# A selective scan with two expert layers: the first layer's experts run per part in place of per pair, and the stages follow each other in fewer steps

## The chip, the cores and the metric

The kernel runs on one core of one Trainium2 chip. The metric is the time of one execution on the device in microseconds, as the median of several runs. The core has five engines with a queue each: TensorE (PE, its weight loads PEld), VectorE (DVE), ScalarE (ACT), GpSimd (POOL) and SyncE (SP), which here issues most transfers. They meet only through semaphores.

## The reference

Four blocks on x of 4 x 1024 tokens with 128 channels, each added to x and each behind a layer norm: a selective state-space scan (256 inner channels, 16 states), a mixture of 8 experts with the best two of each token, a gated linear attention with a decay scan, and a mixture of 8 experts with the best one and a capacity of 256 rows.

```python
# block 1: scan over time, 16 states per inner channel
def step(h, e):
    a_t, b_t, u_t, c_t = e
    h = a_t * h + b_t * u_t[..., None]
    y_t = jnp.einsum('bdn,bn->bd', h, c_t)
    return (h, y_t)
...
# block 2: top 2 of 8 experts, I = 336
w, sel = jax.lax.top_k(route, TOP_K)
w = jax.nn.softmax(w.astype(jnp.float32), axis=-1).astype(x.dtype)
cw = jnp.zeros((T, E), x.dtype).at[jnp.arange(T)[:, None], sel].add(w)
for e in range(E):
    h = x @ W1[e] + b1[e]
    a, g = jnp.split(h, 2, axis=-1)
    act = a * jax.nn.silu(g)
    out = out + cw[:, e:e + 1] * (act @ W2[e] + b2[e])
...
# block 3: running sums with decay, then a gate
running_kv = _causal_decay_scan(k * v, decay, kv_init)
running_ksum = _causal_decay_scan(k, decay, ksum_init)
den = jnp.clip(jnp.sum(q * running_ksum, axis=-1, keepdims=True), 1e-06, None)
out = q * running_kv / den
...
# block 4: rank of a token within its best expert, up to CAPACITY rows each
rank_e = jnp.cumsum(onehot, axis=0) - onehot
h = jax.nn.gelu(jnp.einsum('ech,ehi->eci', dispatch, wi), approximate=False)
expert_out = jnp.einsum('eci,eih->ech', h, wo)
```

## The kernel before

The tokens are cut into 8 parts of 512 (`H`), two of each batch. The program is one list of 257 steps, and in each step every engine has a fixed piece of each stage; a stage's offset says in which step. All orders below are the loops `for t in range(STEPS)` of the five engines.

The scan. Part b's scan takes steps 15 + 16 b to 30 + 16 b, one state per step. GpSimd makes the input products a step ahead (L554, 2 per step) and one output product a step behind (L562); ScalarE the decays (L692, 2); VectorE runs the two scans (L1148) and the other output product (L1156); TensorE adds both outputs into PSUM two steps later (`add_outputs`, L901). Rings of 3 to 6 buffers let an engine be one to three steps ahead. Part b + 1's input projections lie in the steps before its scan (L885, L941, L945, `inputs`).

The first expert layer. Offset `D_F` = 18 steps after its start a part's scan is finished (`y3`), projected, normed and routed; `slots_of_pairs` then counts, for a pair of parts (one batch), how many tiles of 128 rows each expert has, and each token's row. A pair has up to (2 x 1024 + 8 x 127) // 128 = 23 tiles (`NTL`), 92 in all. Offset `D_E` = 29 after the second part's scan start GpSimd scatters tokens by indirect DMA (L576, two in each of 8 steps), then tiles run one per step: SyncE loads the tile's expert weights (`w_s`, 336 and 168 KB) up to four tiles ahead, TensorE makes gate and up (`gate_up`, L923, bias L924), ScalarE the silu (L777), VectorE the product one step later (L1270, `act_s`). Every 4 tiles (`GRP`) the outputs are made (L987, L989) and stored; GpSimd gathers each part's rows (L591), and `combine` adds them (L1281). TensorE's up half waits for the product of the tile before, since both use one bank.

ScalarE's exponentials and its silu need different tables, so `tables` issues a table load (L663) at each change: two in a step that has a tile.

Attention starts at `D_C` = 93 steps after a part's scan and takes 18 steps, the last layer's routing at `D_G` = 115 and takes 12; for the last part both are 5 steps sooner. So the scan ends in step 142, the tiles of the four pairs run in steps 74-96, 106-128, 138-160 and 170-192, attention of part 7 begins in step 215. The routing ends in 4 indirect DMAs (L616). When all parts are dispatched, the last layer's 8 experts run (L1061, L1084, L1071) and GpSimd scatters the results (L640).

TensorE fills two side banks in turn with everything else (`side_fills` gives the order, `make` the work); `fill` waits until the bank's last content was read, so that the order of the fills is also an order of waits.

## Time and profile before

| | us |
|---|---|
| median of 3 runs | 1208.23 |
| lowest, highest | 1206.52, 1210.28 |
| profiled execution, time | 1212.52 |
| its span | 1210.7 |
| mean granted clock of TensorE | 0.83 |
| moved by all transfers | 155.28 MB |

The table's last four lines are of one profiled execution; its span, 1210.7 us, is 1.8 us less than its time. Busy time is the union of an engine's instructions, and a matmul's end is modelled. In the trace a scan step is one pair of L1148, so the first scan of each part bounds the windows below: 50.7, 120.5, 200.5, 288.2, 383.5, 489.1, 593.0 and 714.5 us, and the last scan step starts at about 826 us.

### The profile page before, as it was taken

What the parts mean: (1) busy time and instruction counts of PE and PEld (TensorE: products, weight loads), DVE (VectorE), ACT (ScalarE), POOL (GpSimd) and SP (SyncE); (2) the same over time, 40 slices, a digit from 0 to 9 for tenths busy, and PEclk for the clock granted to TensorE, in tenths of its full rate; (3) what the DMA queues carried; (4) which work ended last, traced back from release to release, by engine and by line L of the source; (5) the groups of instructions that cost most, each with busy time, mean ns of one, the idle gap of its engine ahead of it and who ended that gap; (6) DMA issues with size and microseconds to landing.
All of it is one profiled execution on the core that took longest, in us unless ns stands there. A gap on an engine that the chain in (4) does not pass through costs nothing.

```text
span 1210.7 us, 14691 instructions
## 1 busy us (share of the span) xinstructions
PE 863.0 (71%) x4024; PEld 570.7 (47%) x4024; DVE 834.3 (69%) x1871; ACT 648.6 (54%) x1041; POOL 708.1 (58%) x618
## 2 busy tenths in 40 slices
PE   4286785864688998787789977578687878634354
PEld 2032331321346765444556654256586878423254
DVE  3487969976866867878887889996555555566611
ACT  1467364472288888549578863353653454423331
POOL 3587868759865656887747577774127411442123
PEclk9699888885988998899889987688887898756577
DMA  8645435336534666645346556333765455100021
GB/s 275 115 114 129 117 82 130 104 89 166 120 114 113 200 184 191 200 115 157 104 136 182 155 167 181 76 104 99 235 187 152 136 153 158 42 22 12 19 63 31
DMA packets 135378, 155.28 MB, mean 128 GB/s; under 512 B 16069, under 2 KB 85822, under 8 KB 135168
## 3 DMA queue, kind: packets, MB, share of 16 engines
q1 hardware_dynamic: 128208, 138.83, 42.0%
q0 software_dynamic: 7088, 15.51, 4.0%
q8 instruction: 33, 0.54, 0.2%
q14 instruction: 49, 0.40, 0.1%
HBM read 134.35 MB, written 23.25 MB: 130 GB/s over the span
## 4 chain that ended last, share of the span: by engine, by line
PE 34%; DVE 23%; issue 14%; POOL 12%; ACT 9%; SPq 4%; DMA 2%; DVEq 0%; POOLq 0%; ACTq 0%
PE ps L923 8%; PE ps L901 6%; POOL ring L554 5%; PE ps L987 5%; ACT L663 4%; DVE ps L1148 4%; PE ps L941 3%; DVE ring L1148 3%; POOL ring L562 3%; ACT ps L692 2%; PE ps L924 2%; POOL token_scratch L576 2%; PE ps L885 1%; SPq L395 1%; PE ps L1084 1%
## 5 line engine op out<-in xcount | busy, mean ns | idle before, releaser
L554 POOL TENSOR_TENSOR ring<-chan,ring 128x512 f32<-128x512 f32 x256 | 322.3, 1276 | 183.3 <-DVE ps L1148 84.8
L901 PE MATMUL ps<-ring,consts_s 128*128 128x512 f32 x512 | 291.9, 699 | 85.8 <-POOL ring L562 85.5
L663 ACT ACT_TABLE_LOAD x181 | 232.2, 1283 | 68.1 <-PE ps L924 23.3
L923 PE MATMUL ps<-xgT,w_s 128*112 128x128 f32 x1104 | 209.8, 317 | 66.5 <-DVE act_s L1270 48.3
L692 ACT ACTIVATE ps<-chan,neg_a 128x512 f32<-128x512 f32 x256 | 175.8, 690 | 137.5 <-DVE ring L1156 74.4
L923 PEld LDWEIGHTS ps<-xgT,w_s 128*112 128x112 f32 x1104 | 173.3, 197 | 90.9 <-DVE act_s L1270 52.2
L901 PEld LDWEIGHTS ps<-ring,consts_s 128*128 128x128 f32 x512 | 105.7, 223 | 212.1 <-POOL ring L562 113.7
L562 POOL TENSOR_TENSOR ring<-ring 128x512 f32<-128x512 f32 x128 | 164.3, 1284 | 2.8 <-DVE ring L1148 2.5
L1270 DVE TENSOR_TENSOR act_s<-ps,sg 112x384 f32<-112x384 f32 x92 | 50.9, 553 | 122.4 <-PE ps L989 86.4
L924 PE MATMUL ps<-sel,bias_s 72*112 72x128 bf16 x552 | 129.7, 235 | 0.0
L1148 DVE TENSOR_TENSOR_SCAN ring<-ps,carry,ring 128x512 f32<-128x512 f32 x64 | 81.8, 1278 | 47.4 <-ACT ps L692 31.7
L1148 DVE TENSOR_TENSOR_SCAN ring<-ps,ring 128x512 f32<-128x512 f32 x64 | 77.9, 1217 | 43.5 <-ACT ps L692 32.5
L1156 DVE TENSOR_TENSOR ring<-ps,ring 128x512 f32<-128x512 f32 x128 | 88.5, 692 | 6.3 <-PE ps L901 2.0
L576 POOL DMA_INDIRECT token_scratch<-xn_f,slot x64 | 65.8, 1029 | 45.5 <-DVE slot L1251 29.8
L591 POOL DMA_INDIRECT got<-expert_scratch,slot x64 | 68.5, 1070 | 28.5 <-issue 17.2
L1148 DVE TENSOR_TENSOR_SCAN ps<-ps,carry,ring 128x512 f32<-128x512 f32 x64 | 81.6, 1275 | 2.9 <-ACT ps L692 2.6
L616 POOL DMA_INDIRECT dispatch_scratch<-rows,sidx x32 | 32.4, 1011 | 84.8 <-DVE sidx L1394 76.4
L1148 DVE TENSOR_TENSOR_SCAN ps<-ps,ring 128x512 f32<-128x512 f32 x64 | 77.8, 1215 | 2.2 <-ACT ps L692 2.2
L924 PEld LDWEIGHTS ps<-sel,bias_s 72*112 72x112 bf16 x552 | 78.9, 143 | 0.0
L941 PE MATMUL ps<-nT,w_tap 128*128 128x512 f32 x128 | 67.3, 677 | 15.1 <-ACT chan L735 14.4
L987 PE MATMUL ps<-w_s,act_s 112*128 112x128 f32 x552 | 76.1, 288 | 0.8 <-ACT att L793 0.8
L987 PEld LDWEIGHTS ps<-w_s,act_s 112*128 112x128 f32 x552 | 71.9, 197 | 7.9 <-issue 4.5
(246 smaller groups left out, 1242.4 us busy)
## 6 DMA issues: line engine op xcount, KB each, us to landing
ring<-bc_scratch SPq DMA_DIRECT2D x128, 512.0 KB, 5.7
w_s<-in_w SPq DMA_DIRECT2D x92, 336.0 KB, 4.0
w_s<-in_w SPq DMA_DIRECT2D x92, 168.0 KB, 5.0
xg<-token_scratch SPq DMA_DIRECT2D x20, 256.0 KB, 5.8
expert_scratch<-yo SPq DMA_DIRECT2D x20, 256.0 KB, 5.7
dispatch_scratch<-ring POOLq DMA_DIRECT2D x1, 2064.0 KB
chan<-dispatch_scratch SPq DMA_DIRECT2D x8, 258.0 KB, 2.9
res<-in_x SPq DMA_DIRECT2D x8, 256.0 KB, 13.0
```

What stands on the lines that cost most here:

```text
L554: G.tensor_tensor(bx[:, g % UR, :], dtu[:, b % 2, h, :], bc[:, m % BCR, 0, :], ALU.mult)\
L562: G.tensor_tensor(hc[:, m % CR, 0, :], hs[:, m % HR, :], bc[:, m % BCR, 1, :], ALU.mult)\
L576: G.indirect_dma_start(out=xs_dram[i % 2], out_offset=bass.IndirectOffsetOnAxis(ap=slot[:, i % 2, part, c, tt:tt + 1], axis=0), in_=xn_f[: ...
L663: S.preload_act_table_set(which)
L692: S.activation(dA[:, h, :], dt[:, b % 2, h, :], ACT.Exp, scale=neg_a[:, h, n:n + 1])\
L901: mm(yacc[:, h, :], ident, hc[:, (b * N + n) % CR, h, :], start=False, stop=(n == N - 1)).then_inc(acc_done, 1)
L923: mm(o_, w1_s[:, j % W1R, at:at + IC], tokens, start=True, stop=False)
L924: last = mm(o_, bias_s[:, at:at + IC], which, start=False, stop=True)
L941: last = mm(bank, w_tap[:, s, h * P:(h + 1) * P], nT[:, s:s + H], start=(s == 0), stop=(s == TAPS - 1))
L987: mm(o_, act_s[:, j % AR, jj * TR:(jj + 1) * TR], w2_s[:, j % W2R, jj, :], start=(jj == 0), stop=False)
L1148: V.tensor_tensor_scan(to, dA[:, h, :], bx[:, g % UR, :], before, ALU.mult, ALU.add)\
L1156: V.tensor_tensor(hc[:, m % CR, 1, :], dA[:, 1, :], bc[:, m % BCR, 1, :], ALU.mult).then_inc(hc_dve, 1)
```

## The change

`UNITS` lists one part each, so that slots, scatter, tiles and gathers belong to a part. A part has up to (2 x 512 + 8 x 127) // 128 = 15 tiles, 120 in all, in 32 groups for 24. Their steps are computed once in lists: part b's tiles run in steps 47 + 16 b to 61 + 16 b, so 90 of them during the scan (51 before) and 30 behind it. Attention of part b starts in step 72 + 16 b and takes 10 steps, the last layer's routing in step 82 + 16 b and takes 6; the program has 202 steps. The route of the first layer takes 4 steps in place of 10. The fills of attention and of the last routing now stand ahead of the others in a step, and the token scratch is zeroed in 2 transfers of 15 rows per partition in place of 4 of together 2 x 23.

```diff
-    SCAN0 = 15
-    D_F, D_E, D_C, D_G = 18, 29, 93, 115
-    TILE0 = 14
-    TILE_AT = [TILE0 + p for p in range(NTL)]
-    LOAD_AT = [TILE_AT[p - W1R] + 1 - (2 * N if p < W1R else 0) for p in range(NTL)]
-    OUTS_AT = [TILE_AT[min(GRP * g + GRP, NTL) - 1] + 2 for g in range(NG)]
-    GATHER_AT = [OUTS_AT[NG - 1] + 4, OUTS_AT[NG - 1] + 10]
-    SOONER = 5
+    UNITS = [(b,) for b in range(NB)]
+    NTL = [(2 * H * len(unit) + E * (TR - 1)) // TR for unit in UNITS]
...
+    for unit, ntl in zip(UNITS, NTL):
+        ROUTED.append(scan_at(unit[-1]) + D_F + 5)
+        first_tile = ROUTED[-1] + NT * len(unit) + 5
+        if TILE_STEP:
+            first_tile = max(first_tile, TILE_STEP[-1] + 1)
+        OUTS_STEP += [first_tile + min(m + GRP, ntl) - 1 + 2 for m in range(0, ntl, GRP)]
+        TILE_STEP += [first_tile + m for m in range(ntl)]
+        for m, b in enumerate(unit):
+            GATHER_STEP[b] = OUTS_STEP[-1] + 4 + 6 * m
+            COMBINE_STEP[b] = GATHER_STEP[b] + 5
...
+    ATT = []
+    for b in range(NB):
+        ATT.append(max([COMBINE_STEP[b]] + [at + 8 for at in ATT[-1:]]))
+    MOE = [next(m for m in range(at + 10, at + 30) if not any(a + 2 <= m + 3 < a + 4 for a in ATT)) for at in ATT]
...
-                G.dma_start(rows_of[:, 0:ED * CAP // P, :], zeros[:, :, 0:D]).then_inc(xs_zeroed, 16)
-                G.dma_start(rows_of[:, ED * CAP // P:NTL, :], zeros[:, 0:NTL - ED * CAP // P, D:2 * D])\
-                    .then_inc(xs_zeroed, 16)
+                G.dma_start(rows_of, zeros[:, 0:MOST, 0:D]).then_inc(xs_zeroed, 16)
...
 def side_fills(t):
-            for b, k in parts_at(t, D_C):
-                first += [(n, b) for n in {3: ("attn.T",), 5: ("k", "q"), 7: ("v",), 9: ("den",), 12: ("wide",),
-                                           17: ("attn",)}.get(k, ())]
-                last += [(n, b) for n in {14: ("gate",)}.get(k, ())]
-            for b, k in parts_at(t, D_G):
-                first += [(n, b) for n in {5: ("moe.T",), 7: ("logits",), 9: ("rank",)}.get(k, ())]
-            return first + last
+            for b, k in attention_at(t):
+                now += [(n, b) for n in {2: ("attn.T",), 3: ("k", "q"), 4: ("v",), 5: ("den",), 7: ("wide",),
+                                         8: ("gate",), 10: ("attn",)}.get(k, ())]
+            for b, k in moe_at(t):
+                now += [(n, b) for n in {3: ("moe.T",), 4: ("logits",), 5: ("rank",)}.get(k, ())]
...
+            return now + first + out_of + last
```

The other engines' pieces of attention, route and routing move to the matching steps; nothing is computed in another way.

VectorE at the start of part 3's scan (steps 64 to 66), before: L1148 are the scans, L1156 the output product, `rt_ffn` and `rstd_ffn` the Newton step of the first layer's norm, `xn_f` its application.

```order
L1148 SCALAR_TENSOR_TENSOR ps<-ps,carry,ring 128x512
L1156 TENSOR_TENSOR ring<-ps,ring 128x512
L1148 SCALAR_TENSOR_TENSOR ring<-ps,carry,ring 128x512
L1148 SCALAR_TENSOR_TENSOR ps<-ps,carry,ring 128x512
L1156 TENSOR_TENSOR ring<-ps,ring 128x512
L1148 SCALAR_TENSOR_TENSOR ring<-ps,carry,ring 128x512
L1105 TENSOR_TENSOR rt_ffn<-r_ffn 128x4
L1106 TENSOR_TENSOR rt_ffn<-rt_ffn,var_ffn 128x4
L1107 TENSOR_SCALAR rt_ffn<-rt_ffn 128x4
L1108 TENSOR_TENSOR rstd_ffn<-r_ffn,rt_ffn 128x4
L1121 TENSOR_SCALAR xn_f<-res,mv_ffn,rstd_ffn 128x128 x4
```

The same place after, where L1173 is the scan, L1181 the output product and L1298 a tile's product:

```order
L1142 TENSOR_SCALAR var_ffn<-mv_ffn 128x4
L1173 SCALAR_TENSOR_TENSOR ps<-ps,carry,ring 128x512
L1181 TENSOR_TENSOR ring<-ps,ring 128x512
L1130 TENSOR_TENSOR rt_ffn<-r_ffn 128x4
L1131 TENSOR_TENSOR rt_ffn<-rt_ffn,var_ffn 128x4
L1132 TENSOR_SCALAR rt_ffn<-rt_ffn 128x4
L1133 TENSOR_TENSOR rstd_ffn<-r_ffn,rt_ffn 128x4
L1146 TENSOR_SCALAR xn_f<-res,mv_ffn,rstd_ffn 128x128 x4
L1298 TENSOR_TENSOR act_s<-ps,sg 112x384
L1173 SCALAR_TENSOR_TENSOR ring<-ps,carry,ring 128x512
L1173 SCALAR_TENSOR_TENSOR ps<-ps,carry,ring 128x512
```

The norm's Newton step and application follow its statistics in the same step rather than two steps later, and each step begins with a tile's product.

VectorE at the last part's attention, before: `den` and the second scan of part 7 (L1311 to L1318), then the statistics of part 6's last routing, then L1322.

```order
L1311 TENSOR_SCALAR rden<-ps 128x64
L1313 RECIPROCAL rden<-rden 128x64
L1315 SCALAR_TENSOR_TENSOR att<-decay,carry_kv,att 128x512
L1318 COPY carry_kv<-att 128x1
L1112 BN_STATS st_moe<-res 128x6 x4
L1115 BN_AGGR mv_moe<-st_moe 128x2 x4
L1117 TENSOR_SCALAR var_moe<-mv_moe 128x4
L1322 TENSOR_TENSOR att<-att,ps 128x512
L1324 TENSOR_TENSOR att<-att 128x512
L1105 TENSOR_TENSOR rt_moe<-r_moe 128x4
L1106 TENSOR_TENSOR rt_moe<-rt_moe,var_moe 128x4
L1107 TENSOR_SCALAR rt_moe<-rt_moe 128x4
```

After (L1338 to L1345 are `den` and the second scan, L1349 the product with the transposed reciprocal):

```order
L1338 TENSOR_SCALAR rden<-ps 128x64
L1340 RECIPROCAL rden<-rden 128x64
L1342 SCALAR_TENSOR_TENSOR att<-decay,carry_kv,att 128x512
L1345 COPY carry_kv<-att 128x1
L1349 TENSOR_TENSOR att<-att,ps 128x512
L1351 TENSOR_TENSOR att<-att 128x512
L1355 SCALAR_TENSOR_TENSOR att<-att 128x512
L1356 SCALAR_TENSOR_TENSOR att<-att 128x512
L1360 TENSOR_TENSOR res<-res,ps 128x512
```

Part 6's routing no longer stands between the stages of part 7's attention; it stands ahead of part 7's combine.

## Rows read from the trace of the kernel before

**Rows 1.** The page: busy us (share) xinstructions; DMA in 40 slices.

```profile
PE 863.0 (71%) x4024; PEld 570.7 (47%) x4024; DVE 834.3 (69%) x1871; ACT 648.6 (54%) x1041; POOL 708.1 (58%) x618
...
GB/s 275 115 114 129 117 82 130 104 89 166 120 114 113 200 184 191 200 115 157 104 136 182 155 167 181 76 104 99 235 187 152 136 153 158 42 22 12 19 63 31
```

**Rows 2.** Windows: us, busy (x) per engine, granted clock, DMA share, GB/s.

```profile
50.70:120.50 69.80, 46.28 (x92) 17.72 (x93) 57.77 (x67) 44.77 (x87) 60.38 (x50) 0.87 0.51 131
120.50:200.50 80.00, 59.02 (x132) 24.23 (x132) 68.97 (x113) 41.14 (x58) 60.12 (x48) 0.84 0.41 106
200.50:288.20 87.70, 55.90 (x130) 23.21 (x129) 71.25 (x127) 47.41 (x92) 65.49 (x55) 0.82 0.41 112
288.20:383.50 95.30, 71.83 (x227) 37.86 (x228) 71.24 (x118) 56.93 (x75) 71.98 (x61) 0.80 0.52 137
383.50:489.10 105.60, 97.71 (x549) 69.91 (x548) 76.65 (x142) 87.37 (x140) 63.85 (x53) 0.94 0.60 178
489.10:593.00 103.90, 77.51 (x322) 46.29 (x320) 86.66 (x144) 67.17 (x88) 87.46 (x76) 0.90 0.54 146
593.00:714.50 121.50, 106.88 (x577) 75.12 (x577) 97.09 (x180) 92.28 (x149) 72.03 (x60) 0.92 0.54 158
714.50:829.00 114.50, 77.49 (x293) 48.15 (x294) 103.85 (x188) 47.57 (x74) 85.99 (x73) 0.76 0.41 113
```

**Rows 3.** Windows, only line 1270, VectorE's product of a tile; (x) counts tiles.

```profile
288.20:383.50 95.30, 2.74 (x5) 0.80 0.52 137
383.50:489.10 105.60, 8.82 (x16) 0.94 0.60 178
...
593.00:714.50 121.50, 8.83 (x17) 0.92 0.54 158
...
840.00:908.00 68.00, 7.80 (x14) 0.90 0.71 207
941.00:1003.00 62.00, 7.78 (x14) 0.88 0.50 141
```

**Rows 4.** Windows, all engines, behind the scan.

```profile
840.00:908.00 68.00, 52.73 (x425) 48.58 (x423) 40.09 (x161) 38.51 (x60) 11.57 (x11) 0.90 0.71 207
941.00:1003.00 62.00, 51.27 (x386) 48.13 (x385) 30.51 (x101) 31.34 (x51) 16.64 (x16) 0.88 0.50 141
...
1100.00:1138.00 38.00, 17.10 (x54) 10.52 (x53) 22.81 (x100) 13.87 (x24) 8.38 (x7) 0.59 0.03 9
1137.40:1160.00 22.60, 3.15 (x14) 2.63 (x14) 9.20 (x61) 3.37 (x10) 7.88 (x8) 0.50 0.06 15
1160.00:1210.70 50.70, 32.66 (x208) 29.56 (x208) 5.44 (x24) 15.24 (x25) 15.65 (x16) 0.80 0.19 55
```

**Rows 5.** Timeline of GpSimd in scatter steps: start us, us, instruction.

```profile
299.06 1.31 POOL L562 TENSOR_TENSOR ring<-ring 128x512 f32<-128x512 f32 x1
...
305.27 1.30 POOL L562 TENSOR_TENSOR ring<-ring 128x512 f32<-128x512 f32 x1
```

**Rows 6.** Lines, costliest groups: busy us, mean ns, idle before and its releasers.

```profile
L663 ACT ACT_TABLE_LOAD x181 | 232.2, 1283 | 68.1 <-PE ps L924 23.3 <-PE ps L941 18.5 <-DVE var_attn L1117 7.5
...
L923 PE MATMUL ps<-xgT,w_s 128*112 128x128 f32 x1104 | 209.8, 317 | 66.5 <-DVE act_s L1270 48.3 <-DMA w_s<-in_w 9.7 <-ACT sg L777 8.3
```

**Rows 7.** Windows, only line 663, ScalarE's table loads.

```profile
593.00:714.50 121.50, 41.06 (x32) 0.92 0.54 158
```

**Rows 8.** Timeline of all engines, behind the last tile.

```profile
1035.68 0.56 DVE L1270 TENSOR_TENSOR act_s<-ps,sg 112x384 f32<-112x384 f32 x1 [1.71 <-PE ps L924]
...
1057.73 2.32 DVE L1281 SCALAR_TENSOR_TENSOR res<-got,tokw,res 128x128 f32<-128x128 f32 x8 [3.19 <-issue]
...
1098.85 1.09 PE L885 MATMUL ps<-consts_s,x2n 128*128 128x128 f32 x4 [0.97 <-DVE x2n L1121]
...
1137.34 0.86 DVE L1112 BATCH_NORM_STATS2 st_moe<-res 128x6 f32<-128x128 f32 x4
...
1159.66 1.39 SPq L496 DMA_DIRECT2D chan<-dispatch_scratch  x3
```

More of the change, by code:

```diff
@@ L79, in build_program @@
+    ys_dram = [nc.dram_tensor(f"expert_scratch{n}", (MOST * TR, D), F32, kind="Internal").ap() for n in range(2)]
     RESID, NUMBER, WEIGHT, ROW = D, 2 * D, 2 * D + 1, 2 * D + 2
@@ new lines, in experts @@
+            def experts(t):
+                for u in range(NU):
+                    for g in UNIT_GROUPS[u]:
+                        if t == TOKENS_STEP[g] - 4:
+                            load_tokens(u, g)
+                for j, at in enumerate(LOAD_STEP):
+                    if t == at:
+                        load_weights(j)
+                for u in range(NU):
+                    for g in UNIT_GROUPS[u]:
+                        if t == OUTS_STEP[g] + 2:
+                            store_outputs(u, g)
@@ new lines, in scatter @@
+            def scatter(u, k):
+                if not 0 <= k < len(UNITS[u]) * NT:
+                    return
+                b, tt = UNITS[u][k // NT], k % NT
+                if k == 0:
+                    pool.wait_ge(slot_ready, u + 1)
+                    pool.wait_ge(xn_ready["ffn"], UNITS[u][-1] + 1)
+                    if u < 2:
+                        pool.wait_ge(xs_zeroed, 2 * 16)
+                    else:
+                        wait_last_two(pool, xg_loaded, u - 2)
+                for c in range(2):
+                    G.indirect_dma_start(
+                        out=xs_dram[u % 2],
+                        out_offset=bass.IndirectOffsetOnAxis(ap=slot[:, u, b % PARTS, c, tt:tt + 1], axis=0),
+                        in_=xn_f[:, b % PARTS, tt, :], in_offset=None, bounds_check=MOST * TR - 1, oob_is_err=False)\
+                        .then_inc(xs_scattered[u], 16)
@@ new lines, in gather @@
+            def gather(b, tt):
+                if not 0 <= tt < NT:
+                    return
+                u = UNIT_OF[b]
+                if tt == 0:
+                    wait_last_two(pool, yo_stored, u)
+                    if b:
+                        pool.wait_ge(combined, 2 * b)
+                for c in range(2):
+                    G.indirect_dma_start(
+                        out=got[:, c, tt, :], out_offset=None, in_=ys_dram[u % 2],
+                        in_offset=bass.IndirectOffsetOnAxis(ap=slot[:, u, b % PARTS, c, tt:tt + 1], axis=0),
+                        bounds_check=MOST * TR - 1, oob_is_err=False).then_inc(gathered, 16)
@@ L624, in _ @@
                         inputs_of_scan(b, k)
-                for i, k in batches_at(t, D_E):
-                    experts(i, k)
-                for b, k in parts_at(t, D_C):
+                for u, k in units_at(t):
+                    scatter(u, k)
+                for b in range(NB):
+                    gather(b, t - GATHER_STEP[b])
+                for b, k in attention_at(t):
                     attention(b, k)
@@ L781, in attention @@
                     rstd_of("attn", b)
-                if k == 4:
-                    if b >= 2:
-                        filled(act, "logits", b - 2)
+                if k == 2:
+                    for b0 in range(b):
+                        if MOE[b0] + 3 < ATT[b] + 2:
+                            filled(act, "logits", b0)
                     S.activation(x2nT[:, :], filled(act, "attn.T", b), ACT.Copy).then_inc(has_read("attn.T", b), 1)
-                if k == 6:
+                if k == 3:
                     tables(LOG_EXP)
@@ L975, in make @@
                     last = mm(bank[:, P:P + NT * E], ones_b[:, :], flat, start=True, stop=True)
-                elif name[0:2] == "xg":
-                    g = int(name[2:])
-                    j = b * NG + g
-                    pe.wait_ge(xg_loaded[j % 2], j // 2 * 16 + 16)
-                    last = transposes(lambda m: xg[:, j % 2, m, :], bank, TR, len(group(g)))
-                elif name[0] == "o" and name != "out":
-                    for m, p_ in enumerate(group(int(name[1:]))):
-                        j = b * NTL + p_
+                elif name == "xg":
+                    pe.wait_ge(xg_loaded[b % 2], b // 2 * 16 + 16)
+                    last = transposes(lambda m: xg[:, b % 2, m, :], bank, TR, len(GROUP[b]))
+                elif name == "o":
+                    owner = next(n for n in range(NU) if b in UNIT_GROUPS[n])
+                    for m, j in enumerate(GROUP[b]):
                         pe.wait_ge(act_ready, j + 1)
@@ L1425, in _ @@
                         scan(b, k, 0)
-                for i, k in batches_at(t, D_E):
-                    combine(i, k)
+                combine(t)
                 for b, k in parts_at(t, -SCAN0):
```

393 lines of the change are left out of this document (183 added, 210 removed).

## The prediction

> **What bounds the kernel now.** I read the page's busy shares first, then the busy times in eight windows, one for each part's sixteen scan steps, then the windows after the scan, and last single rows in order of time. The shares say that no engine is full: TensorE 71%, VectorE 69%, GpSimd 58%, ScalarE 54% [rows 1]. The windows show why a mean misleads. The scan runs from 50.7 to 829 us, 778.3 us in eight windows of 69.8 to 121.5 us [rows 2]. Windows without tiles have every engine idle an eighth or more of the time: in window 3 VectorE is busy 71.25 of 87.70 us and TensorE 55.90. Windows with a tile in every step are another case. Window 5 has 16 tiles [rows 3], TensorE busy 97.71 of 105.60 us and a granted clock of 0.94; window 7 has 17 tiles, TensorE 106.88, VectorE 97.09 and ScalarE 92.28 of 121.50 us [rows 2, 3]. Behind the scan lie 1210.7 - 829 = 382 us. Tiles run there until 1035.7 us, and from the first to the fifteenth of them it is 68 and 62 us [rows 3, 4, 8], and from there to the end nothing but gathers, attention, routing and the last layer is left: 175 us, at a granted clock of 0.50 to 0.80 [rows 4]. So the kernel has two bounds: a scan whose steps become dear where tiles lie in them, and a tail in which a single chain runs with the engines half empty. The change trades one for the other.
>
> **Part by part.** Windows below are those of the parts (window 1 is part 0).
>
> The start. The four zeroing transfers become two and 8 of 23 tiles of each scratch are zeroed no more, 1 MB less in all, in the first slice of the page, which moves 275 GB/s [rows 1]: 3.8 us of transfers. GpSimd's first product stands behind these loads, so I take -2 us (between 0 and -4).
>
> Window 2 gets the scatter of part 0: 4 steps with two indirect DMAs each. The rows show what such a step costs when GpSimd is the one that is late: its row repeats after 305.27 - 299.06 = 6.2 us [rows 5], against a mean step of 80.00 / 16 = 5.0 in that window. 4 x 1.2 = +5; I take +4 (0 to +9).
>
> Window 3 now holds 15 tiles and 4 scatter steps. It is what window 5 was (16 tiles, the rest of a scatter), so 105.6 us instead of 87.7: +18 (+14 to +22).
>
> Window 4 has 15 tiles instead of 5, 4 steps with gathers, 4 with scatters, and seven of the eleven steps of the first attention. Between window 5 (105.6, no attention) and window 7 (121.5, one attention) I take 113: +18 (+12 to +28).
>
> Windows 5, 6 and 7 become alike: 15 tiles, one route with its slots, one attention, one routing of the last layer, 16 indirect DMAs and 4 dispatches. The nearest row is window 7 of before, 121.5 us. From it go two tiles; to it come the last layer's routing, whose window holds 9.20 us of VectorE and 3.15 us of TensorE [rows 4], about 1.6 us for slots counted for every part, and some eleven indirect DMAs on GpSimd. VectorE: 97.1 - 1.1 + 9.2 + 1.6 = 107 us. TensorE: 106.9 - 2 x 2.9 + 3.2 = 104, where 2.9 is the tile's share read from windows 3 and 5, (97.7 - 55.9) / 16 = 2.6, and from the tail, 51.27 / 14 = 3.7, nearer to the first. GpSimd: 72.0 + 11 x 1.02 + 4 = 87. Two engines near 105 us. In window 7 the fuller engine filled 88%, in window 5 93%, in window 8 91% [rows 2]. 107 / 0.87 = 123. So window 5 +16 (121, its first attention steps are fewer), window 6 +20 (124 for 103.9), window 7 +2 (124).
>
> Window 8 has no inputs of a next part, 15 tiles for 7, and otherwise what window 8 of before had: VectorE 103.85 us there was for an attention, a routing, two combines and a route. I take 111 to 114 for 114.5: -2 (-5 to +8).
>
> The shorter distances. Stages that had one or two steps between them now follow in the next step, or in the same: k and q are made, copied by ScalarE and used by VectorE in one step; the logits' bank is filled and read in neighbours. A wait there stops VectorE with the following scan queued behind it, and behind that the next tile's product, for which TensorE's second half of gate and up waits. The whole kernel has 48.3 us of such waits of the gate-up matmuls for 92 tiles [rows 6]. At that rate, 0.52 us each, the 39 tiles that move into the scan bring 20 us. Part of it is in the windows that I compared with; I add +10 (0 to +30).
>
> Sum of the scan: 4 + 18 + 18 + 16 + 20 + 2 - 2 + 10 = +86, and -2 for the start.
>
> ScalarE. 58 more table loads (239 by the program's order for 181) at 1283 ns are 74 us [rows 6], all in the scan. Window 7 has 32 loads, 41.06 us, in its 92.28 [rows 7]; a full window has 34 after, so ScalarE stays near 95 us and under the other two: cost nothing while windows take 120 us. The Trainium skill, in ScalarE: Activation LUTs, section What ACT_TABLE_LOAD costs, puts a switch at about 2.66 us, the load and a drain behind it. By that window 7 would have held 92.3 + 32 x 1.38 = 136 us of ScalarE in 121.5 us, which the row excludes; by it each of windows 5 to 7 would take 12 us more than summed here and the kernel 1228 us. As the row excludes it, it has no chance of its own.
>
> Transfers. 28 more tiles load 28 x 504 KB = 14 MB, 9% of the bytes. TensorE waited 9.7 us for weights in all 92 tiles [rows 6], and the DMA share of window 5 is 0.60: hidden, at most 3 us more.
>
> The tiles behind the scan. Before, the tiles of the third pair and all 23 of the fourth are behind it, until 1035.7. After, parts 6 and 7: 30 tiles. Read by program step, the first of part 6 lies where before one began at 840 us, and takes, as the fifteen did there, 68 us (with the load of the last layer's weights in it, as now); two steps, 6 us; and fifteen at the second rate, 62 us [rows 3, 4]. So the last tile's product starts at 840 + 68 + 6 + 62 = 976 us plus the shift of the scan, against 1035.7: -60 (-50 to -66).
>
> Behind the last tile. Before: 22 us from its product to the first combine (1057.7), then the second combine, the rest of attention 5, attention 6 and 7 and four routings, until 1159.7; then the last layer, 51 us [rows 8, 4]. After, part 6's attention lies beside the tiles of part 7, its routing beside the last gather, and only part 7's chain is left: 22 us to the combine, 2.3 for it, 4 to the transposes, 33 for attention (38.5 us in the rows from 1098.9 to 1137.3, in which a routing is interleaved; I take off 5), and 22.3 for the routing up to the load of the dispatched rows (1137.3 to 1159.7) [rows 8]. 22 + 2 + 4 + 33 + 22 = 84 for 124: -40 (-30 to -44). The last layer is as it was.
>
> Sum: -2 + 86 - 60 - 40 = -16 on the span of 1210.7. The profiled execution took 1212.5, 4.3 us over the median of 1208.2, so against the median: 1192 us.
>
> **The rivals.** A. **The two full engines don't overlap.** VectorE at 107 us and TensorE at 104 us come in turns, because each step ends in a handshake. Window 6 of before is a sign: VectorE 86.66 and GpSimd 87.46 of 103.9, 84%. At 80%, 107 / 0.8 = 134 us for each of windows 5 to 7 and 8 us more in windows 4 and 8: 3 x 11 + 16 = +49, so 1241 us, slower. It decides from +3 us on each of five windows, where the gain of 16 is gone. Against it speaks window 5, full at 93% with a tile in every step.
> B. **TensorE has room and the scan stretches less.** Then VectorE alone sets the windows, 107 / 0.93 = 115, and the added waits vanish: 3 x 8 + 10 off, 1158 us. For it speaks that weight loads filled 75.12 of 121.5 us in window 7 [rows 2]. The Trainium skill, in Perfetto Trace Analysis, section Identifying the Most-Contended Engine, holds that busy matmuls are a poor measure and that the weight loads' share is the better one; by it TensorE is at 62% there. Against it: in window 5 TensorE's busy time grew by 42 us over window 3 and the window by 18.
> C. **The tail is not shortened as written.** The serial chain of part 7 takes as long as the interleaved stages did, because each stage waits for one engine's latency, not for its work. Then -40 becomes -24, and with 1208 the result is no change. For it speaks the granted clock of 0.50 in its last stretch; against it, VectorE was busy 22.81 of 38 us from 1100 on [rows 4], so some of the time was work, not latency.
>
> **How the numbers follow.** Forecast 1192 us, chance 0.45; its own range, from the bounds of windows 5 to 7 and of the waits, is 1172 to 1208. A 0.33, B 0.13, C 0.09. A measurement of this kernel can tell 0.3%, 3.6 us. Faster by more: 0.42 of the forecast's 0.45 and B, 0.55; within: C and 0.03, 0.12; slower: A, 0.33. The range leaves out the ends of A and B: 1155 to 1243.
>
> **What would show it.** In the profile after: windows of 16 scan steps near 123 us in parts 4 to 6 (134 for A, 115 for B), the last scan near 913 us, 15 products of a part in 60 to 70 us behind it, the last product near 1060, and 150 us or less from there to the last row (135 as summed; 150 for C). Wrong would be most of all a window in which neither engine passes 85%, or products of tiles behind the scan that wait for weights or for a scatter.

## The result, and the profile after

The changed kernel takes 1295.4 us, the median of 4 runs (1290.5 to 1298.7), beside 1207.4 us for the kernel before on the same chip: a ratio of 1.073 with a 95% interval from 1.068 to 1.079. It is slower by 88 us. The forecast was 1192 us and a range up to 1243, so both the sign and the range were wrong. The profiled execution has a span of 1296.9 us, for 1210.7.

The page after, busy us (share) xinstructions, to hold against [rows 1]:

```profile
PE 972.6 (75%) x4752; PEld 668.6 (52%) x4752; DVE 854.4 (66%) x1955; ACT 740.8 (57%) x1143; POOL 709.1 (55%) x616
```

The windows after, columns as in [rows 2]: seven windows of the scan, those of parts 1 to 7; two stretches with tiles behind the scan; and two behind the last tile.

```profile
119.10:207.80 88.70, 64.66 (x154) 28.30 (x154) 71.94 (x127) 41.60 (x59) 67.22 (x56) 0.82 0.47 131
207.80:314.90 107.10, 95.10 (x502) 64.26 (x501) 75.17 (x142) 84.23 (x136) 67.20 (x57) 0.94 0.56 157
314.90:444.20 129.30, 109.89 (x537) 74.62 (x536) 95.20 (x175) 86.94 (x114) 80.53 (x69) 0.87 0.54 158
444.20:583.00 138.80, 112.68 (x568) 77.61 (x567) 110.13 (x240) 97.51 (x161) 85.64 (x72) 0.88 0.50 146
583.00:725.10 142.10, 115.79 (x568) 78.69 (x567) 110.47 (x239) 93.39 (x127) 85.21 (x72) 0.87 0.48 139
725.10:864.70 139.60, 111.26 (x568) 77.24 (x567) 106.42 (x239) 97.50 (x161) 85.68 (x73) 0.89 0.50 141
864.70:999.30 134.60, 102.70 (x516) 73.27 (x515) 98.96 (x216) 78.35 (x107) 79.40 (x67) 0.82 0.46 131
1005.00:1080.00 75.00, 58.17 (x383) 52.04 (x381) 36.71 (x164) 32.67 (x53) 21.81 (x21) 0.82 0.59 171
1080.00:1166.00 86.00, 69.19 (x492) 63.70 (x491) 33.83 (x119) 34.88 (x58) 18.17 (x17) 0.84 0.42 118
1166.00:1245.90 79.90, 24.74 (x93) 16.34 (x91) 35.94 (x164) 16.85 (x35) 20.67 (x20) 0.56 0.06 17
1245.90:1296.90 51.00, 33.05 (x208) 29.67 (x208) 5.47 (x24) 15.24 (x25) 15.65 (x16) 0.80 0.20 55
```

The loss lies in the scan and in the tiles behind it. A full window (parts 4 to 6, a tile in nearly every step) takes 139 to 142 us, where the forecast had 121 to 124, and no engine fills it: VectorE is busy 110.5 of 142.1 us, 78%, TensorE 81%. The prediction had named this as its sign of being wrong, a window in which neither engine passes 85%. The last scan step begins at 999.3 us (forecast 913), the last tile's product at 1165.7 (forecast 1060). From there to the end it is 131 us, for 175 before and 135 in the forecast.

The groups of lines that answer to [rows 6], columns the same:

```profile
L692 ACT ACT_TABLE_LOAD x239 | 306.6, 1283 | 68.7 <-DVE var_moe L1142 16.8 <-PE ps L968 15.2 <-DVE ring L1173 13.9
...
L950 PE MATMUL ps<-xgT,w_s 128*112 128x128 f32 x1440 | 294.9, 331 | 155.9 <-DVE act_s L1298 81.2 <-ACT sg L804 71.8 <-issue 2.7
```

The gate-up matmuls wait 81.2 + 71.8 = 153 us for the product and the silu of the tile before, 1.28 us for each of 120 tiles. Before it was 48.3 + 8.3 us for 92, 0.62 for each. Weights are no longer among the three largest releasers.

One step shows it. VectorE after, in order of time, with the middle of the chain left out (L1173 is the scan, L1181 its output product, L1397 to L1421 the last layer's routing, L1298 the product of a tile):

```profile
653.68 1.27 DVE L1173 TENSOR_TENSOR_SCAN ring<-ps,carry,ring 128x512 f32<-128x512 f32 x1
654.87 1.27 DVE L1173 TENSOR_TENSOR_SCAN ps<-ps,carry,ring 128x512 f32<-128x512 f32 x1
656.17 0.69 DVE L1181 TENSOR_TENSOR ring<-ps,ring 128x512 f32<-128x512 f32 x1
656.84 2.14 DVE L1397 COPY tot<-cum 128x8 f32<-128x8 f32 x1
...
660.73 2.00 DVE L1411 COPY rows<-rank 128x4 f32<-128x4 f32 x1
...
663.77 0.17 DVE L1421 CAST sidx<-rank 128x4 uint32<-128x4 f32 x1
663.88 0.56 DVE L1298 TENSOR_TENSOR act_s<-ps,sg 112x384 f32<-112x384 f32 x1
664.35 1.27 DVE L1173 TENSOR_TENSOR_SCAN ring<-ps,carry,ring 128x512 f32<-128x512 f32 x1
```

TensorE and ScalarE in the same stretch; in brackets the idle time before an instruction and its releaser:

```profile
658.44 0.22 PE L951 MATMUL ps<-sel,bias_s 72*112 72x128 bf16 x1
664.49 0.77 PE L950 MATMUL ps<-xgT,w_s 128*112 128x128 f32 x2 [5.82 <-DVE act_s L1298]
665.05 0.31 PE L951 MATMUL ps<-sel,bias_s 72*112 72x128 bf16 x1
```

```profile
661.01 0.48 ACT L804 ACTIVATE sg<-ps 112x384 f32<-112x384 f32 x1
665.65 1.28 ACT L692 ACT_TABLE_LOAD   x1 [4.15 <-DVE ring L1173]
```

The rows show a queue, not an engine that lacks speed. The tile's product stands on VectorE behind 7 us of small instructions (656.8 to 663.9). TensorE's second half of gate and up needs the bank that the product empties, so it stops for 5.8 us, and behind it stand the fills that the next step's chain on VectorE will want. So the two engines take turns. Each turn costs more than its wait: the first pair of matmuls after this pause takes 0.77 us, the same pair 6 us earlier 0.42.

The small instructions themselves hardly wait. In the step shown they run one behind the other. Over the whole scan, 952 us, this is all that VectorE waited for at lines other than the scan's and the product's (total us, times, longest):

```profile
DVE res L1212 <- PE ps L988: 6.4, 4, 2.4
DVE logits_moe L1387 <- PE ps L1045: 6.4, 4, 3.5
DVE att L1326 <- ACT att L821: 6.2, 2, 4.0
DVE rt_attn L1130 <- ACT r_attn L707: 4.5, 3, 1.7
DVE tot L1397 <- PE ps L1051: 3.6, 2, 2.7
DVE att L1329 <- ACT att L821: 0.6, 2, 0.3
```

That is 28 us. In the step shown it is the length of the chain, not a wait in it, that delays the product. Beside that the product waits 63.3 us for the silu and 66.8 us for the output matmuls over the whole kernel.

### The profile page after: what moved, and what is told of

Its sections match the earlier page's. It is cut to its first block and busy times, and to the rows that moved or that the text cites. A ratio compares the mean times of both kernels' runs of the same rounds, so it can differ in the third digit from the quotient of the medians.

```text
span 1296.9 us, 16780 instructions
## 1 busy us (share of the span) xinstructions
PE 972.6 (75%) x4752; PEld 668.6 (52%) x4752; DVE 854.4 (66%) x1955; ACT 740.8 (57%) x1143; POOL 709.1 (55%) x616
## 5 line engine op out<-in xcount | busy, mean ns | idle before, releaser
L950 PE MATMUL ps<-xgT,w_s 128*112 128x128 f32 x1440 | 294.9, 331 | 155.9 <-DVE act_s L1298 81.2
L927 PE MATMUL ps<-ring,consts_s 128*128 128x512 f32 x512 | 308.2, 732 | 49.3 <-POOL ring L588 49.1
L950 PEld LDWEIGHTS ps<-xgT,w_s 128*112 128x112 f32 x1440 | 232.5, 204 | 203.4 <-issue 112.0
L927 PEld LDWEIGHTS ps<-ring,consts_s 128*128 128x128 f32 x512 | 109.8, 235 | 159.9 <-issue 93.6
L951 PE MATMUL ps<-sel,bias_s 72*112 72x128 bf16 x720 | 174.1, 242 | 0.0
L1298 DVE TENSOR_TENSOR act_s<-ps,sg 112x384 f32<-112x384 f32 x120 | 66.4, 553 | 131.5 <-PE ps L1015 66.8
L951 PEld LDWEIGHTS ps<-sel,bias_s 72*112 72x112 bf16 x720 | 107.3, 149 | 0.0
L1173 DVE TENSOR_TENSOR_SCAN ring<-ps,carry,ring 128x512 f32<-128x512 f32 x64 | 81.7, 1277 | 37.2 <-ACT ps L721 23.6
L1012 PEld LDWEIGHTS ps<-w_s,act_s 112*128 112x128 f32 x720 | 98.0, 204 | 14.8 <-issue 13.5
L1173 DVE TENSOR_TENSOR_SCAN ring<-ps,ring 128x512 f32<-128x512 f32 x64 | 77.9, 1217 | 39.7 <-ACT ps L721 34.7
L1012 PE MATMUL ps<-w_s,act_s 112*128 112x128 f32 x720 | 102.5, 294 | 0.0
L1181 DVE TENSOR_TENSOR ring<-ps,ring 128x512 f32<-128x512 f32 x128 | 88.5, 691 | 4.4
L1173 DVE TENSOR_TENSOR_SCAN ps<-ps,carry,ring 128x512 f32<-128x512 f32 x64 | 81.7, 1276 | 9.1 <-ACT ps L721 9.0
L1173 DVE TENSOR_TENSOR_SCAN ps<-ps,ring 128x512 f32<-128x512 f32 x64 | 77.9, 1218 | 13.9 <-ACT ps L721 11.7
L804 ACT ACTIVATE sg<-ps 112x384 f32<-112x384 f32 x120 | 58.7, 489 | 10.0 <-PE ps L951 9.0
```

The lines of the kernel that those rows point to most:

```text
L927: mm(yacc[:, h, :], ident, hc[:, (b * N + n) % CR, h, :], start=False, stop=(n == N - 1)).then_inc(acc_done, 1)
L950: mm(o_, w1_s[:, j % W1R, at:at + IC], tokens, start=True, stop=False)
L951: last = mm(o_, bias_s[:, at:at + IC], which, start=False, stop=True)
L1012: mm(o_, act_s[:, j % AR, jj * TR:(jj + 1) * TR], w2_s[:, j % W2R, jj, :], start=(jj == 0), stop=False)
L1173: V.tensor_tensor_scan(to, dA[:, h, :], bx[:, g % UR, :], before, ALU.mult, ALU.add)\
L1181: V.tensor_tensor(hc[:, m % CR, 1, :], dA[:, 1, :], bc[:, m % BCR, 1, :], ALU.mult).then_inc(hc_dve, 1)
```

## The experiments

Eighteen kernels were run. Times are medians; ratios, with 95% intervals, are to the kernel before, which took 1204 to 1208 us beside them. "Windows" are the full ones, of parts 4 to 6.

**1. Which half of the change costs?** The change makes the units smaller and the distances shorter. Each half alone:

```diff
# e1_pairs_short: the changed kernel with pairs
+    UNITS = [(0, 1), (2, 3), (4, 5), (6, 7)]
# e3_mixed_short: pairs, the last two parts alone
+    UNITS = [(0, 1), (2, 3), (4, 5), (6,), (7,)]
# e2_parts_long: the changed kernel, stages and fills at the steps of before
-        ROUTED.append(scan_at(unit[-1]) + D_F + 5)
+        ROUTED.append(scan_at(unit[-1]) + D_F + 11)
...
-        ATT.append(max([COMBINE_STEP[b]] + [at + 8 for at in ATT[-1:]]))
+        ATT.append(max([COMBINE_STEP[b] + 0 - (0 if b == NB - 1 else 0)] + [at + 11 for at in ATT[-1:]]))
+    MOE = [at + 22 for at in ATT]
...
```

> The changed kernel with one list altered: units of two parts (23 tiles each, 92 in all, 58 of them during the scan), everything else, the short distances above all, as changed. Theory T (the tiles that moved into the scan, 90 against 51, cost what was lost): the scan stretches by what 7 tiles cost, windows of 16 steps stay near those of before (121.5 us at most), and the short distances gain behind the scan: about 1185 us, 1165 to 1205. Theory D (the short distances cost it, since engines wait for each other within one step): windows with attention and routing reach 130 us and more although they hold no more tiles than before: 1240 us or more.

> The changed kernel with units (0,1), (2,3), (4,5), (6), (7): pairs where the scan runs, single parts where the tail is (99 tiles, 58 during the scan, 212 steps). Theory T: the scan as in the kernel with pairs, and the tail starts the last attention 8 steps sooner: about 1175 us, faster than both kernels. Theory D: 1230 us or more.

> The changed kernel with units of one part (120 tiles, 85 during the scan), but with the distances within route, attention and last routing, the order of the fills and of ScalarE's pieces as before the change; 227 steps. Theory T: windows of 16 steps with a tile in each stay at 135 to 140 us, scan as long as in the changed kernel less five tiles, tail some 20 us longer: about 1300 us. Theory D: full windows fall to about 122 us, the scan by 60 to 80 us: about 1240 us.

Measured: e1 1324.4 us (1.101 [1.095, 1.107]), e3 1323.3 (1.099 [1.094, 1.103]), e2 1256.8 (1.044 [1.040, 1.048]). The short distances cost 117 us with pairs (1324 for 1207) and 39 with parts (1295 for 1257); parts cost 49 us at the long distances. Each half loses alone. e2 also takes back the order of the fills and of ScalarE's pieces, and no run parts these from the distances. e1 has its longest windows, 136.9 and 154.0 us, where the attentions of both parts of a pair fall, so it is no clean measure of distance.

**2. Is it the work in a tile?** Two kernels take work out of e2 behind the fifth tile; e4 takes the tile's function out of the changed kernel. All three leave out computation: e7 two of three column blocks of gate and up; e8 besides them the silu (a copy of 8 columns in its place) and all but 8 columns of the product; e4 the silu, with a plain copy in its place that works with the table of the exponentials.

```diff
# e7_third_of_gate_up; e8_tiles_emptied adds the narrow product
-                    for jj in range(NJ):
+                    for jj in range(NJ if j < AR else 1):
# e4_no_tables
-                    tables(SILU_TANH)
-                    S.activation(sg[:, j % 2, :], gate, ACT.Silu).then_inc(silu_ready, 1)
+                    tables(LOG_EXP)
+                    S.activation(sg[:, j % 2, :], gate, ACT.Copy).then_inc(silu_ready, 1)
```

> The kernel with units of one part and the old distances (1257 us), in which TensorE makes one of the three column blocks of gate and up for every tile behind the fifth: 12 of 18 matmuls of a tile, some 2.3 us of TensorE, are left out. If TensorE's work bounds a full window, windows 6 and 7 fall from 135 and 139 us by 25 us or more. If the waits between engines or VectorE do, they fall by less than 12.

> As the run with a third of gate and up, and ScalarE's silu on 8 columns as a copy that needs no table, VectorE's product on 8 columns: what is left of a tile is its transfers, its outputs' matmuls and the chain of semaphores. If the tile's work is what a full window pays (theory T), windows 6 and 7 fall to some 100 us. If they stay above 120 us, what fills them is attention, routing and the route, which meet there more densely than before.

> The changed kernel with a copy in place of the experts' silu, so that ScalarE needs no other table for a tile (the first expert layer's activation is left out; some 200 of the 239 loads, 1.28 us each, go). If the table loads cost nothing, as I predicted, since ScalarE is busy 97 of 139 us in a full window: 1290 us. If they lie on the chain of a step (decays, load, silu, load, decays of the next step, on which VectorE's scan waits): 2.6 us off each of 90 steps with a tile, up to 200 us; half of it would be 1190 us.

Measured: e7 1240.6 us, e8 1213.7 (one execution each), e4 1242.0 (1.031 [1.026, 1.035]). e7's page:

```profile
PE 840.3 (68%) x3372; PEld 526.0 (42%) x3372; DVE 889.2 (72%) x1955; ACT 707.2 (57%) x1117; POOL 714.4 (58%) x616
```

TensorE has 100 us less to do than in e2 (840.3 for 939.9) and the kernel is 16 us faster; the windows of parts 5 and 6 take 135.0 and 136.4 us for 134.9 and 139.1. What TensorE no longer does it waits: for the product 164.6 us for 105.7. TensorE's work is not what fills these windows. In e8 most of a tile's work is gone from three engines, and the two windows still take 130.5 and 131.9 us, above the 120 us from which the forecast lays them to attention, routing and route. But it keeps the order of the queues: its TensorE waits 163.2 us for the product. e4 has 75 table loads in place of 239, 210 us of ScalarE less, and gains 53 us. The prediction had the loads as free, and here they are not: at 53 / 164 = 0.32 us each the 58 added ones are 19 us, an estimate, since the function changed with them and the saving was spread over tiles in and behind the scan.

**3. Are the attention's neighbours to blame?**

```diff
# e5_mixed_long: units (0,1) (2,3) (4,5) (6) (7), stages at the steps of before
# e6_route_long: the changed kernel, the route alone at the old distances
+        ROUTED.append(scan_at(unit[-1]) + D_F + 11)
```

> Units (0,1), (2,3), (4,5), (6), (7) with the distances, the fill order and the attention steps of the kernel before (attention 7 in step 215): during the scan it is the kernel before, behind it are 47 tiles for 41, of which part 7's come in one unit. If what the parts gained lies in the tail (the last tile to the end 131 us in the changed kernel, 175 before), and the distances do nothing there since empty steps cost no time: scan end near 826 us, tiles 26 us longer, then 35 to 40 us shorter: about 1197 us. If the shorter distances were what shortened the tail: no gain there, 1235 us.

> The changed kernel with the first layer's route alone back at its old distances (fills, statistics, norm and ranks in ten steps), attention and last routing short as changed. In the changed kernel the fourth step of every window takes 13 us, with tiles or without (13.6 us in window 2, where there is none, against 6.6 before); if that is the price of the short route, 6 to 7 us in each of 8 windows go and the time is about 1245 us. If attention's distances are the dear ones, it stays above 1280 us.

Measured: e5 1246.4 us (1.036 [1.030, 1.042]), e6 1348.7 (1.122 [1.115, 1.129]). e5 is slower than either forecast. Its scan has the work of the kernel before at nearly the same steps, and yet ends 17.5 us later (843.6 for 826.1), and from the last tile to the end it takes 173 us, where before took 175: single parts in the tail alone shorten nothing there. e6 landed on the dear side of its forecast, above 1280: it has longer distances than the changed kernel and is 53 us slower, with windows of 150 to 153 us, so longer distances alone do not help. It moves attention and tiles by six steps against the inputs and the scan's other work. That it matters what stands in one step together is a reading; no run isolated it.

**4. The product ahead of the small instructions.** This came from the rows of the step above. Nothing is removed: on VectorE the tile's product goes right behind the second scan of its step, and on ScalarE the silu right behind the decays.

```diff
 # ScalarE
                         decays(b, k, 1)
+                experts_silu(t)
...
-                experts_silu(t)
 # VectorE
             for t in range(STEPS):
-                gated(t)
...
                         output_of_scan(b, k)
+                gated(t + 1)
                 for b, k in parts_at(t, D_F):
                     route_norm(b, k)
```

> The changed kernel; on VectorE the product of a tile stands right behind the second scan of its step, ahead of the small instructions of routing, attention and the last layer's routing, and on ScalarE the tile's silu stands right behind the decays. Theory (a loop through two queues): in the changed kernel TensorE waits 81.2 us for act_s, since the product stands on VectorE behind small instructions that themselves wait for TensorE's fills of the same step, so that each step costs TensorE's part plus VectorE's part. With the product ahead these waits fall below 40 us, the full windows go from 139 to some 125 us, and the time to 1225 to 1255 us. Rival (the windows are long by the work itself, or by the small instructions wherever they stand): the waits move to other lines, windows stay within 4 us of 139, and the time is within 15 us of 1295.

Measured: **1184.4 us (0.985 [0.981, 0.989])**, 111 us under the changed kernel and 21 under the kernel before, against a forecast of 1225 to 1255. Its page, three full windows, the gate-up group, and VectorE and TensorE around the same chain:

```profile
PE 919.4 (78%) x4752; PEld 633.1 (54%) x4752; DVE 870.9 (74%) x1955; ACT 720.6 (61%) x1129; POOL 705.2 (60%) x616
```

```profile
417.90:544.00 126.10, 108.32 (x568) 75.44 (x567) 112.60 (x240) 92.24 (x157) 85.13 (x72) 0.91 0.57 162
544.00:670.80 126.80, 107.44 (x567) 74.10 (x566) 114.51 (x240) 87.19 (x123) 84.70 (x72) 0.92 0.55 154
670.80:796.80 126.00, 108.64 (x568) 73.70 (x567) 111.84 (x240) 92.27 (x157) 85.17 (x72) 0.91 0.54 157
```

```profile
L950 PE MATMUL ps<-xgT,w_s 128*112 128x128 f32 x1440 | 266.2, 309 | 39.7 <-DVE act_s L1298 30.9 <-ACT sg L804 4.2 <-issue 4.1
```

```profile
611.52 0.69 DVE L1181 TENSOR_TENSOR ring<-ps,ring 128x512 f32<-128x512 f32 x1
612.13 0.55 DVE L1298 TENSOR_TENSOR act_s<-ps,sg 112x384 f32<-112x384 f32 x1
612.59 2.22 DVE L1397 COPY tot<-cum 128x8 f32<-128x8 f32 x1
...
619.60 0.17 DVE L1421 CAST sidx<-rank 128x4 uint32<-128x4 f32 x1
619.78 1.28 DVE L1173 TENSOR_TENSOR_SCAN ring<-ps,carry,ring 128x512 f32<-128x512 f32 x1
```

```profile
612.73 0.47 PE L950 MATMUL ps<-xgT,w_s 128*112 128x128 f32 x2 [0.41 <-DVE act_s L1298]
```

The same 7 us of small instructions stand there (612.6 to 619.8), but behind the product. TensorE waits 0.41 us in place of 5.82 and works meanwhile. Over the whole kernel its waits for silu and product fall from 153 to 35 us. The full windows take 126 to 127 us where they took 139 to 142, and VectorE fills 89 to 90% of them. TensorE's granted clock is 0.91 or 0.92 there, for 0.87 to 0.89, and its busy time is some 5 us less in each window.

**5. The two moves apart.**

> The changed kernel with half of e9_product_first: the tile's silu stands early on ScalarE, the product on VectorE stays where the changed kernel has it. If the queue of VectorE holds TensorE (81.2 us waiting for act_s), the gain is the small part of the 111 us: the wait of 71.8 us for the silu goes and turns up as wait for the product, 1265 to 1295 us. If the silu was what held the loop, most of the gain is here: 1190 to 1230 us.

The silu early, the product where it was: 1270.0 us (1.052 [1.048, 1.056]), 25 of the 111 us. The gate-up group of e13:

```profile
L950 PE MATMUL ps<-xgT,w_s 128*112 128x128 f32 x1440 | 276.9, 316 | 151.4 <-DVE act_s L1298 143.4 <-ACT sg L804 6.6 <-issue 1.0
```

The wait for the silu goes, 71.8 to 6.6, and comes back as a wait for the product, 81.2 to 143.4. The two waits together hardly change, 150 us for 153, so their sum is no price either. The queue of VectorE holds the loop; the other 86 us come with the product's move. (The product alone was not moved: it would wait for a silu that stands behind ScalarE's part of the same chains.)

**6. The same edit where the distances are others.**

> The kernel before with the same reordering as e9_product_first. By the loop through two queues it gains as well, but less, since in its long distances the fills are read a step later than they are made: 1170 to 1200 us. By the rival no change, 1200 to 1215 us.

> Pairs at the short distances (e1_pairs_short, 1324 us) with silu and product ahead. If the cost of the short distances (116 us with pairs) is the product's place, it falls to 1215 to 1245 us; if it is the two attentions of a pair in one window (137 and 154 us), which the order doesn't change, it stays above 1280 us.

> Parts at the old distances (e2_parts_long, 1257 us) with silu and product of a tile ahead of the small instructions. By the loop its full windows go from 135 and 139 us to some 125, and the time to 1195 to 1220 us, above the 1184 of the short distances since its scan has as much work and its tail 8 us more. If the loop belongs to the short distances alone, as the -6 us of e11_before_product suggest, it stays at 1240 to 1257 us.

> The changed kernel with the old distances for the route alone (e6_route_long, 1349 us) and silu and product ahead. By the loop the 150 us windows fall to some 125 and the time to 1185 to 1215 us; if its 53 us over the changed kernel have another cause (which steps the attention falls on), at least 1230 us.

| | product behind the chains | product ahead |
|---|---|---|
| pairs, long (before) | 1207 | 1199.3 (0.995 [0.993, 0.998]) |
| pairs, short (e1) | 1324.4 | 1220.1 (1.010 [1.006, 1.015]) |
| parts, long (e2) | 1256.8 | 1267.0 (1.048 [1.043, 1.053]) |
| parts, short (changed) | 1295.4 | 1184.4 (0.985 [0.981, 0.989]) |
| parts, route long (e6) | 1348.7 | 1253.9 (1.038 [1.034, 1.043]) |

The ratios are to the kernel before beside each run; by them the first row gains 6 us. The three kernels with short attention gain 95 to 111 us, the two with the old distances -10 to +6. So, by these runs, what the short distances cost hangs on the product's place. Why it costs so much there and not at the old distances is not shown. Waits inside VectorE's chains are not the reason: over the scan they are 28 us in the changed kernel and 25 in e9, whose chains wait nearly as before and hold no product up. At the old distances the edit does shorten TensorE's waits for silu and product, from 109.5 to 75.1 us (e2, e14), but VectorE's wait for the output matmuls, the stall of the next section, grows from 119.1 to 140.2. Whether that stall took the gain is open, since it was not removed with the product in its old place. That e16 stays 70 us above e9 is another cause, and open too.

With the edit in both kernels the change is worth what was forecast, 1184.4 us for 1199.3, -15 for -16.

**7. The stall at the end of a group of four tiles.** Before and after, VectorE also waits for the output matmuls, 86.4 and 66.8 us: the fifth product overwrites a slot that they still read. One slot more (and a later copy of the outputs on ScalarE), first at the price of a slot for weights:

```diff
# e10_wider_ring (changed kernel), e12_before_ring (kernel before)
-    W1R, W2R, AR, BCR, UR = 4, 2 * GRP, GRP + 1, 6, 4
+    W1R, W2R, AR, BCR, UR = 4, 2 * GRP - 1, GRP + 2, 6, 4
# e17_parts_long_ring (e14), e18_product_ring (e9): the room from the silu's second slot
+    W1R, W2R, AR, BCR, UR = 4, 2 * GRP, GRP + 2, 6, 4
+        sg = sb("sg", [IC, 1, NJ * TR])
```

> The changed kernel with six slots for products in place of five (and seven for the second weights in place of eight, to make room), and ScalarE's copy of the finished outputs behind the decays of its step. Theory (each group of four tiles ends in a stall): VectorE waits 66.8 us in 19 waits for the matmuls of the outputs, since the product of the tile two behind a group overwrites a slot that they read; with one slot more these waits all but vanish and the time falls by 20 to 50 us, to 1245 to 1275. Rival (the wait only stands in for TensorE being late by its own work): the same time goes to waits for gate and up, and the time stays within 8 us of 1295.

> The kernel before with the same six slots and later copy as e10_wider_ring. VectorE waits 86.4 us in 19 waits for the matmuls of the outputs there. By the theory of the stall 1150 to 1185 us; by its rival within 8 us of 1207.

Measured: e10 1316.0 us (1.093 [1.088, 1.097]), e12 1237.9 (1.028 [1.022, 1.032]): both worse, and no test of the stall. The waits of e10 show why:

```profile
POOL ring L580 <- DMA ring<-bc_scratch: 104.4, 22, 9.6
```

With seven slots a weight load waits longer for the outputs, and behind it on SyncE's queue stand the loads of B and C, for which GpSimd now waits 104.4 us, 2.9 in the changed kernel (in e12 75.6, 14.2 in the kernel before).

> e14_parts_long_product (parts at the old distances, 1267 us) with six slots for products, room for which comes from keeping one silu in place of two, and ScalarE's copy of the finished outputs behind the second decay of its step. In e14 VectorE waits 140.2 us in 22 waits for the output matmuls and ScalarE 103.7 us; in e9_product_first 25.4 and 32.8. If this stall is what parts pay at the old distances, the waits go and the time falls by 40 to 70 us, to 1197 to 1227 us. If VectorE only waits there for a TensorE that is late anyway, they turn up at other lines and the time is 1250 to 1275 us.

> e9_product_first (1184 us) with the same edit. It has 25.4 us of this wait on VectorE and 32.8 us on ScalarE, so by the stall 1165 to 1182 us, and a version faster than both kernels by more; by the rival, or if the one silu that is kept makes ScalarE wait for the product, 1180 to 1195 us.

Measured: e17 1235.4 us (1.028 [1.024, 1.031]), 32 under e14; e18 **1177.6 us (0.977 [0.973, 0.981])**, the fastest of all. VectorE's largest wait in e14, one instance of it, and the product's group in e17:

```profile
DVE act_s L1297 <- PE ps L1014: 140.2, 22, 11.2
```

```profile
653.90 0.56 DVE L1297 TENSOR_TENSOR act_s<-ps,sg 112x384 f32<-112x384 f32 x1 [11.16 <-PE ps L1014]
```

```profile
L1301 DVE TENSOR_TENSOR act_s<-ps,sg 112x384 f32<-112x384 f32 x120 | 66.3, 553 | 111.6 <-ACT sg L806 79.4 <-PE ps L954 26.4 <-issue 4.5
```

The stall was real, and it was part of what parts paid at the long distances: 140 us of wait gone, 32 us gained, less than the 40 to 70 expected. VectorE's wait for the silu grew from 46 to 79 us instead; how much of that the single silu slot causes is not shown. e17 is still 51 us above e9, with windows of 136 and 141 us for parts 5 and 6, where e9 has 127 and 126. That rest stays open; the phase of the stages within the sixteen steps is a guess, and no run isolated it.

## Why the prediction was wrong

- **The shorter distances: the step that failed.** The prediction wrote the queue down: something holds VectorE, behind it stands the product, and for that TensorE's second half of gate and up waits. It priced this at +10 us (0 to +30), and that term was mis-sized. It took 0.52 us per tile from the order of before and charged it to the 39 tiles that move into the scan. Measured, the same wait is 81.2 us for 120 tiles, 0.68 each, and it rises for all of them; with the wait for the silu, which the term left out, it is 153 us for 57, +96. Each pause also costs ScalarE and the fills that queue behind it. What was named as the holder was also off: a wait of a stage for a fill of its own step. All waits inside VectorE's chains are 28 us in the whole scan; in the step shown the chain's own length, 7 us, stands ahead of the product. With silu and product moved ahead, and nothing else altered, the kernel takes 1184 us, 111 less and 8 from the forecast of 1192. That closeness is partly luck: there windows 5 to 7 are 2 to 5 us longer than forecast each, and the tiles behind the scan take 132 us where 147 were forecast.
- **Windows.** Forecast and measured as changed, then with the product ahead: window 3, 105.6: 107.1, 98.5. Window 4, 113: 129.3, 113.6. Windows 5 to 7, 121, 124, 124: 138.8, 142.1, 139.6, then 126.1, 126.8, 126.0. Window 8, 111 to 114: 134.6, 116.6. Window 2 was to grow by 4 us and grew by 9, inside its bounds.
- **Busy times.** VectorE 107 forecast, 106 to 110 measured; GpSimd 87, 85 to 86; ScalarE near 95, 93 to 98. TensorE 104, 111 to 116, and 107 to 109 with the product ahead. The work was counted nearly rightly; what TensorE has above its 104 shrinks from 7 to 12 us to 3 to 5 with the product ahead. The order was what the sum did not price.
- **Fill of 0.87.** It came from windows of a kernel in which TensorE waited half as long per tile, 0.62 us for 1.28. As changed the fuller engine fills 80 to 81%, with the product ahead 89 to 90%.
- **Table loads cost nothing.** Wrong as a rule: e4 gains 53 us of which some belongs to the 58 added loads (19 by its rate). Window 7 of before showed that ScalarE has room in the mean; it did not show that a load may stand in the loop of one tile for free. In the order of e9 no run took loads away.
- **Transfers hidden.** Right: TensorE's gate and up matmuls have no wait for weights among their three largest, at a DMA share of 0.48 to 0.50 in full windows.
- **The start.** First scan at 47.3 for 50.7: -3.4, forecast -2 (0 to -4).
- **Tiles behind the scan.** From the first to the fifteenth product of a part 68 and 62 us were forecast; measured 83 and 74 (1005.0 to 1087.7 and 1091.3 to 1165.7), and 72 and 53 with the product ahead. The product's place costs here too: the last product is 166 us behind the last scan step as changed (1165.7 - 999.3), and 132 with the product ahead (1045.1 - 913.4). Forecast of both points: 913 and 1060.
- **Behind the last tile.** Right in its sum: 131 us, forecast 135, before 175, where rival C had 150.
- **Rival A** came nearest: 134 us for a window, slower than before, and two engines that take turns, which the rows show. Its end of 1241 us was still 54 short. The handshake alone is not the reason: with the same handshakes and the same work the windows take 126 us once the queue is in another order. **Rival B**, that TensorE has room, is half true: a tenth of its work taken away gave 16 us (e7), but the windows of e2 stood.

## What to carry to other kernels

Before stages are moved closer together, list for each in-order queue what will stand ahead of the instruction that frees a shared bank, and count its work as well as its waits: in the step shown the delay of 7 us was all work. An instruction that another engine waits for in every step is then worth trying ahead of chains that nobody waits for until the next step. It gave 111 us here with nothing taken away, 104 and 95 in two relatives, and 6 and -10 in two others, so it has to be measured for each schedule. And a wait per item read in the old order is no price for the new one.

## What was not expected of the hardware

Small VectorE instructions can take twelve times their usual time. One line over the whole changed kernel (duration min/median/max in ns), and two rows each of VectorE and GpSimd:

```profile
L1397 DVE COPY tot<-cum x8: 174/176/2153, 517.7 to 1235.7; 128x8 f32<-128x8 f32 x8
```

```profile
649.06 3.66 DVE L1157 CAST experts_moe<-indices_moe 128x32 f32<-128x32 uint32 x1
...
656.84 2.14 DVE L1397 COPY tot<-cum 128x8 f32<-128x8 f32 x1
```

```profile
648.97 1.28 POOL L588 TENSOR_TENSOR ring<-ring 128x512 f32<-128x512 f32 x1
650.19 2.49 POOL L580 TENSOR_TENSOR ring<-chan,ring 128x512 f32<-128x512 f32 x2
...
656.42 2.52 POOL L580 TENSOR_TENSOR ring<-chan,ring 128x512 f32<-128x512 f32 x2
```

The cast ends at 652.72, the two products of GpSimd at 652.68; the copy at 658.98, GpSimd's at 658.94. The same copy takes 174 ns elsewhere. 33 small instructions of VectorE over 0.9 us (64 columns at most) end so within 0.1 us of a GpSimd product in this kernel, 54 us together. The Trainium skill, in GPSIMD Engine Reference, section Key points, says that GpSimd shares its memory interfaces with VectorE and contends with VectorE's instructions in a two-port mode or with two SBUF inputs. The rows fit that, though they do not show which mode an instruction runs in, and the delay lasts until GpSimd's instruction, or a row of them, is over. No run took GpSimd's work away, so this rests on the ends that coincide. It makes the chains that the product stood behind longer, 4 of the 7 us in the step shown. It is not what the change added: by the same count the kernel before has 43 such instructions, 64 us, and e9, the faster order, 42 and 81 us.
